# Norm folded into the cross attention's query product, two root sums on GpSimd, int8 rounding

## The chip, the cores and the metric

The kernel runs on all eight cores of one Trainium2 chip. Each core takes one of the eight sequences of the batch (256 tokens by 256 features) with a full set of weights, and no core waits for another. The metric is the device time of the slowest core in microseconds; less is better.

## The reference

One decoder layer in front-norm form, in float32. LN is the layer norm without weights.

```
x = x + hyperbolic_attention(LN(x))           # 16 heads of 16; distances by arccosh, softmax of -distance
x = x + cross_attention(LN(x), context)       # 16 heads, 77 context rows, biases on q, k, v and out
x = x + ffn(LN(x))                            # 8-bit activations, ternary weights:
                                              # linear 256->1024, depthwise conv of 3, silu, linear 1024->256

# cross attention, queries = LN(x)
q = queries @ Wq + bq ; k = ctx @ Wk + bk ; v = ctx @ Wv + bv
A = softmax(q k^T / sqrt(16)) ; out = (A v) @ Wo + bo

# second rounding of the ffn, one scale a token
scale = 127 / max(|h|) ; hq = round(h * scale) / scale
```

The second norm is LN of x after the first residual, x1 = x + Z Wo, where Z is the first attention's output before its output projection. Its rows need a mean and a standard deviation over the 256 features.

## The kernel before

The 256 tokens lie on the 128 partitions in two halves, tt = 0 and 1. The program is written out engine by engine, each engine's list in its own block, with semaphores between; the order in each list is fixed by hand. Nothing is planned by a program.

First attention. GROUPS = 8 groups, m = 0 to 7: 0 to 3 are the four head groups for the query half 0, 4 to 7 for half 1. For each, `pe_group` makes products of distances and inverses in PSUM, `dve_recip` and `dve_u` form U from them, `act_root` takes roots, `add_roots` (L976) adds two arrays of 128x1024, `act_ln` and `act_weights` make the softmax weights, and `pe_pv` multiplies with V. For groups 0 to 3 the sum is of two roots, and GpSimd makes it; for 4 to 7 (ONE_ROOT) it is U + sqrt(U(U+1)), whose argument `dve_x` makes (L602), and VectorE makes the sum. Then, for each half: `act_ot` or `dve_ot` copies the result out of PSUM, `pe_ob` transposes it, `dve_z` divides by the softmax sum, `pe_zT` and `dve_zT` transpose Z, and `pe_y` adds Z Wo onto x, which `pe_residual` has put into the bank: y, the first residual.

Second norm and queries. `dve_moments` takes mean and variance of y, `dve_x1b` keeps y + bo, GpSimd's `pool_rstd` (L241) takes the reciprocal root by a power, `dve_normalise` (L246) makes the normed rows XN, `pe_exT` (L410) and `dve_exT` (L640) transpose them, `pe_qx` (L414) multiplies with XWq and `dve_qx` (L644) adds the bias. `pe_kv` and `dve_kv` make keys KX and values VX of the context.

Cross attention. For each of four head groups b: scores `pe_sx`, the maximum `dve_max`, the subtraction `dve_less_max`, the exponential `act_px`, the transposes `pe_pT` with their copies on ScalarE or VectorE, and `pe_xo`. Between them stand, on VectorE, the cut of the rounded weights W1 and W2 to -1, 0, 1 (`dve_wcut`, L831), whose rounding and putting are GpSimd's (`pool_wround`, `pool_wput`).

`pe_warm` issues matmuls whose results nobody reads. In front of the last linear, Y (1024 features in four pairs of 128 columns) is scaled by a row (`scale_y`, L773) and rounded by adding and subtracting 12582912 to ZQ in bf16: pairs 0 and 2 on VectorE, pair 3 on ScalarE in two passes (`act_zq`, L957), pair 1 on GpSimd and VectorE. `pe_f` takes the pairs in the order 0, 2, 3, 1.

The order on VectorE around the change (L1143 on): last `dve_x`, `dve_ot(0)`, sums 4 and 5, `dve_z(0)`, sum 6, `dve_zT(0)`, sum 7, moments. On TensorE (L1235 on): pv 0 to 3, kv, `pe_ob(0)`, residual, transposes of Z, y(0), pv 4, transposes of the norm, pv 5, qx, pv 6, pv 7, scores.

## Time and profile before

| what | us |
|---|---|
| median of 3 runs (102.04 to 102.89) | 102.29 |
| the profiled execution | 102.32 |
| its span on the slowest core (core 2) | 100.3 |
| busy: TensorE, VectorE, ScalarE, GpSimd | 76.3, 74.6, 61.7, 36.2 |

The span runs from the first to the last instruction of the slowest core. Busy time is the time in which an engine had an instruction at work; two pipelined instructions on one engine overlap in the records, so that starts, not durations, tell the pace. A time "from issue to issue" is the difference of two starts. GpSimd's records are rougher than the others.

### The profile page before, as it was taken

To read this page: it belongs to the slowest core of one execution; us is meant where nothing else is said; L and a number is where in the kernel's file an instruction comes from. 1 tells how busy PE (TensorE), PEld (TensorE's weight loads), DVE (VectorE), ACT (ScalarE), POOL (GpSimd) and SP (SyncE) were. 2 spreads that over 40 slices of the span, in tenths; PEclk is the share of its full clock that TensorE was granted. 3 is DMA by queue.
4 is the path that set the end of the run, shared out by engine and by line. 5 is a ranking of instruction groups with operands and counts; after the bars stand their busy time and mean duration, and the time that the engine had idled before them with its cause. 6 is when DMAs were issued, how large, how long until landed. Compare 5 with 4: busy or idle time off the path is not lost.

```text
span 100.3 us, 1908 instructions; the slowest of 8 cores (98.5 to 100.3 us)
## 1 busy us (share of the span) xinstructions
PE 76.3 (76%) x752; PEld 56.4 (56%) x752; DVE 74.6 (74%) x167; ACT 61.7 (62%) x83; POOL 36.2 (36%) x36
## 2 busy tenths in 40 slices
PE   0099989949688179995879588899779499997650
...
DMA packets 4752, 5.21 MB, mean 52 GB/s; under 512 B 1083, under 2 KB 3976, under 8 KB 4744
## 3 DMA queue, kind: packets, MB, share of 16 engines
...
## 4 chain that ended last, share of the span: by engine, by line
PE 26%; POOL 18%; issue 17%; DVE 15%; DMA 14%; ACT 4%; SPq 2%; DVEq 1%; POOLq 0%
DMA Wst<-in_w 14%; POOL U L979 9%; PE pB L522 5%; POOL S L807 4%; DVE MX L652 3%; POOL S L812 2%; POOL S L809 2%; PE pB L418 2%; PE pB L255 2%; PE pA L474 2%; PE pA L507 2%; DVE S L774 2%; PE pA L438 2%; PE pB L363 2%; PE pA L431 2%
## 5 line engine op out<-in xcount | busy, mean ns | idle before, releaser
L343 PE MATMUL pA<-QKT 20*128 20x128 f32 x80 | 5.7, 424 | 5.2 <-DVE U L599 3.9
L979 POOL TENSOR_TENSOR U<-S,R 128x1024 f32<-128x1024 f32 x4 | 9.3, 2370 | 0.0
L343 PEld LDWEIGHTS pA<-QKT 20*128 20x128 f32 x80 | 4.3, 290 | 6.5 <-DVE U L599 4.8
L896 ACT ACTIVATE U<-S 128x2048 f32<-128x2048 f32 (+1 forms) x5 | 7.7, 1567 | 0.3
L892 ACT ACTIVATE S<-U 128x2048 f32<-128x2048 f32 x4 | 7.6, 1902 | 0.2 <-DVE U L979 0.2
L244 POOL TENSOR_TENSOR Ers<-Eve,minus_half 128x1 f32<-128x1 f32 x2 | 1.1, 556 | 17.8 <-DVE Eve L234 17.8
L255 PE MATMUL pB<-ident,XN 128*128 128x128 f32 x8 | 2.4, 402 | 6.3 <-DVE XN L701 5.2
L807 POOL TENSOR_SCALAR S<-Wst 128x1024 f32<-128x1024 f32 x1 | 3.6, 3635 | 9.2 <-DMA Wst<-in_w 9.2
L774 POOL TENSOR_TENSOR S<-S,E 128x512 f32<-128x512 f32 x1 | 1.4, 1372 | 15.1 <-ACT E L949 15.1
L841 POOL TENSOR_SCALAR W<-Wst 128x2048 bf16<-128x2048 f32 x2 | 3.8, 1900 | 8.3 <-DVE Wst L835 8.3
L901 ACT ACTIVATE R<-R 128x308 f32<-128x308 f32 x8 | 3.5, 456 | 4.8 <-DVE R L657 4.8
L273 PE MATMUL pB<-Wqk,XNT 128*128 128x512 f32 x8 | 5.9, 903 | 0.0
L363 PE MATMUL pB<-U,V 128*32 128x128 f32 x128 | 5.8, 336 | 0.0
L589 DVE TENSOR_SCALAR U<-pA 128x1024 f32<-128x1024 f32 x4 | 4.9, 1218 | 1.2 <-PE pA L343 1.2
L438 PE MATMUL pA<-ident,R 128*77 128x128 f32 x32 | 5.5, 316 | 0.2
L909 ACT ACTIVATE PXT<-pA 77x512 f32<-77x512 f32 x6 | 3.5, 590 | 3.4 <-PE pA L438 3.4
L522 PE MATMUL pB<-U,S 128*128 128x256 f32 x24 | 5.5, 379 | 0.0
L438 PEld LDWEIGHTS pA<-ident,R 128*77 128x77 f32 x32 | 4.4, 174 | 1.5 <-ACT R L901 1.3
L255 PEld LDWEIGHTS pB<-ident,XN 128*128 128x128 f32 x8 | 1.1, 188 | 7.4 <-issue 5.0
L554 DVE TENSOR_REDUCE NRM<-R 128x32 f32<-128x512 f32 x2 | 1.4, 686 | 5.1 <-ACT R L851 5.1
L882 ACT ACTIVATE S<-U 128x1024 f32<-128x1024 f32 x4 | 4.2, 1052 | 1.4 <-DVE U L599 1.3
L363 PEld LDWEIGHTS pB<-U,V 128*32 128x32 f32 x128 | 4.6, 133 | 0.9 <-ACT U L896 0.4
...
## 6 DMA issues: line engine op xcount, KB each, us to landing
...
```

The source lines that it names most:

```text
L255: last = pe.transpose(bank[:, k * P:(k + 1) * P], src[:, tt, k * P:(k + 1) * P], ident[:, :])
L273: last = pe.matmul(pB[2 + tt][:, :], XNT[:, k, tt * P:(tt + 1) * P], Wqk[:, k, :], start=(k == 0), stop=(k == DK - 1))
L343: last = pe.matmul(banks[:, i, o:o + P], left[rows, kt * P:(kt + 1) * P], QKT[rows, c, 1, qh * P:(qh + 1) * P], start=True, stop=True)
L363: last = pe.matmul(pB[0][ROW * i:ROW * (i + 1), g * P:(g + 1) * P], V[:, kt, G * g + i, :], w[:, i, kt, :], start=(kt == 0), stop=(kt == T ...
L438: last = pe.transpose(pA[0:NS, b, j * P:(j + 1) * P], PX[:, tt, G * b + j, :], ident[:, :])
L522: last = pe.matmul(conv_bank(c), TAP[:, k, 2 * CONV_PAIRS.index(i) + c % 2, :], HC[:, c, k:k + T], start=(k == 0), stop=(k == TAPS - 1))
L589: v.tensor_scalar(group_of(U, m), inverses(m), RMAX, -2.0, ALU.min, ALU.mult).then_inc(rm_made, 1)
L807: g.tensor_scalar(half, part, 0.0, -2.0, ALU.min, ALU.mult).then_inc(abs_step, 1)
L882: a.activation(S[:, m, :], U[:, m, :], ACT.Sqrt)
L892: a.activation(S[:, m:m + n, :], U[:, m:m + n, :], ACT.Ln, bias=bias, scale=scale).then_inc(ln_made, n)
L896: a.activation(U[:, m:m + n, :], S[:, m:m + n, :], ACT.Exp, scale=-1.0 if m in ONE_ROOT else -2.0).then_inc(w_made, n)
L979: e.tensor_tensor(U[:, m, :], a[:, m, :], b[:, m, :], ALU.add).then_inc(made, 1)
```

## The change

The second norm is not applied to the rows any more. Its mean is folded into the weight: XWq is centred once over its input features (`pe_xq_sum`, `dve_centre_xq`), after which a mean in the input adds nothing. Its division by the standard deviation is moved behind the product: the bias goes in multiplied by the standard deviation (`pe_bq`, `act_bq`, `dve_std`, `pe_qx_b`), and the exponential's scale is a per-row value (`escale`), the reciprocal deviation over 4. The product itself is split: x1 XWq = x XWq + Z (Wo XWq), with x XWq from the transposed XNT that the first attention already has (`pe_qx_x`; XNT is x less its mean) and Wo XWq made once on the chip (`pe_woT`, `dve_woT`, `pe_wx`, `dve_wx`; `pe_qx_z`). Sums 4 and 6 go from VectorE to GpSimd. The scaled pairs 0, 2, 3 are written as int8 by VectorE and copied to bf16 by ScalarE. Three calls of `pe_warm` (eight matmuls) go, several steps change their places, and GpSimd's put no longer waits for the cut of W2.

```diff
-POOL_SUMS = (0, 1, 2, 3)
+POOL_SUMS = (0, 1, 2, 3, 4, 6)
-ACT_ZQ = 3
+ACT_ZQ = (0, 2, 3)
...
+        YI = U[:, 4, :].bitcast(I8)[:, 0:NC * T].rearrange("p (c t) -> p c t", c=NC)
...
-        def dve_normalise(v, s, tt):
...
+        def pool_std(g, tt):
+            n, one = norms["E"], slice(tt, tt + 1)
+            g.wait_ge(n["vareps"], tt + 1)
+            g.tensor_tensor(estd[:, one], n["ve"][:, one], half[:, one], ALU.pow).then_inc(std_made, 1)
+            g.tensor_tensor(n["rs"][:, one], n["ve"][:, one], minus_half[:, one], ALU.pow).then_inc(n["rstd"], 1)
+            g.wait_ge(n["rstd"], tt + 1)
+            g.tensor_scalar(escale[:, one], n["rs"][:, one], HD ** -0.5, None, ALU.mult).then_inc(escale_made, 1)
...
+        def zT_bank(tt):
+            return (pA[:, 3, 0:D], pB[0][:, 0:D])[tt]
...
-        def pe_exT(pe, tt):
...
-        def pe_qx(pe, tt):
...
+        def pe_woT(pe):
+            pe.wait_ge(late_in, 16 * 6)
+            for k in range(DK):
+                for j in range(DK):
+                    o = (k * DK + j) * P
+                    last = pe.transpose(pB[1][:, o:o + P], Wo[:, j, k * P:(k + 1) * P], ident[:, :])
+            last.then_inc(wot_full, 1)
+        def pe_bq(pe):
+            pe.wait_ge(bq_in, 16)
+            for o in range(DK):
+                last = pe.matmul(pA[:, 1, o * P:(o + 1) * P], bqk[:, 0, o:o + 1].broadcast_to([P, P]), ident[:, :], start=True, stop=True)
+            last.then_inc(bq_full, 1)
+        def pe_xq_sum(pe):
+            pe.wait_ge(u_made, GROUPS)
+            for k in range(DK):
+                last = pe.matmul(pA[:, 1, 0:D], ones[:, :], XWq[:, k, :], start=(k == 0), stop=(k == DK - 1))
+            last.then_inc(xq_sum, 1)
+        def pe_wx(pe):
+            pe.wait_ge(wot_read, 1)
+            pe.wait_ge(xq_centred, DK)
+            for i in range(DK):
+                for k in range(DK):
+                    last = pe.matmul(pA[:, 2, i * D:(i + 1) * D], WoT[:, k, i * P:(i + 1) * P], XWq[:, k, :], start=(k == 0), stop=(k == DK - 1))
+            last.then_inc(wx_full, 1)
...
+        def pe_qx_x(pe, tt):
...
+                    pe.matmul(qx_bank(tt, o), XWq[:, k, o * P:(o + 1) * P], XNT[:, k, tt * P:(tt + 1) * P], start=(k == 0), stop=False)
+        def pe_qx_z(pe, tt):
+            pe.wait_ge(wx_read, 1)
+            pe.wait_ge(zT_read, tt + 1)
...
+                    pe.matmul(qx_bank(tt, o), WoXq[:, k, o * P:(o + 1) * P], ZT[:, tt, k, :], start=False, stop=False)
+        def pe_qx_b(pe, tt):
+            pe.wait_ge(std_put, tt + 1)
...
+                last = pe.matmul(qx_bank(tt, o), BQ[:, o * P:(o + 1) * P], STD[:, tt, :], start=False, stop=True)
...
+        def dve_woT(v):
+            v.wait_ge(wot_full, 1)
+            v.tensor_copy(flat(WoT), pB[1]).then_inc(wot_read, 1)
+        def dve_centre_xq(v):
+            v.wait_ge(xq_sum, 1)
+            for k in range(DK):
+                v.scalar_tensor_tensor(out=XWq[:, k, :], in0=pA[:, 1, 0:D], scalar=-1.0 / D, in1=XWq[:, k, :], op0=ALU.mult, op1=ALU.add).then_inc(xq_centred, 1)
+        def dve_wx(v):
+            v.wait_ge(wx_full, 1)
+            v.tensor_copy(flat(WoXq), pA[:, 2, :]).then_inc(wx_read, 1)
+        def dve_std(v, tt):
+            v.wait_ge(std_made, tt + 1)
+            v.tensor_scalar(STD[:, tt, :], ident[:, :], estd[:, tt:tt + 1], None, ALU.mult).then_inc(std_put, 1)
...
-            a.activation(p, p, ACT.Exp, scale=HD ** -0.5).then_inc(px_made, 1)
+            a.activation(p, p, ACT.Exp, scale=escale[:, tt:tt + 1]).then_inc(px_made, 1)
...
+        def dve_yi(v, i):
+            v.tensor_tensor(YI[:, 2 * i:2 * i + 2, :], Y[:, 2 * i:2 * i + 2, :], pB[1][:, 0:T].unsqueeze(1).broadcast_to([P, 2, T]), ALU.mult).then_inc(yi_made, 1)
...
+            a.activation(ZQ[:, 2 * i:2 * i + 2, :], YI[:, 2 * i:2 * i + 2, :], ACT.Copy).then_inc(zq_made_a, 1)
...
@@ block.gpsimd
-            pool_rstd(g, "E", (0,))
+            g.wait_ge(half_set, 1)
+            pool_std(g, 0)
             g.wait_ge(last_sum_made, len(DVE_SUMS))
             for i in range(2):
                 pool_wround(g, i)
             pool_taps(g)
-            pool_rstd(g, "E", (1,))
-            g.wait_ge(w_cut[1], 2)
+            pool_std(g, 1)
             for i in range(2):
                 pool_wput(g, i)
@@ block.scalar
             a.dma_start(ident[:, :], ident_d).then_inc(id_in, 16)
+            a.dma_start(bqk[:, :, :], xbqk).then_inc(bq_in, 16)
...
                 act_xT(a, tt)
+            act_bq(a)
@@ block.vector
             dve_x(v, GROUPS - 1)
+            add_roots(v, NG + 1, last_sum_made)
+            dve_woT(v)
+            dve_centre_xq(v)
             dve_ot(v, 0)
-            add_roots(v, NG, last_sum_made)
-            add_roots(v, NG + 1, last_sum_made)
+            add_roots(v, NG + 3, last_sum_made)
+            dve_wx(v)
             dve_z(v, 0)
-            add_roots(v, NG + 2, last_sum_made)
             dve_zT(v, 0)
-            add_roots(v, NG + 3, last_sum_made)
             v.wait_ge(y_full, 1)
             dve_moments(v, "E", (0,))
+            dve_kx(v)
+            dve_std(v, 0)
             dve_x1b(v, 0)
-            dve_normalise(v, "E", 0)
-            dve_exT(v, 0)
-            dve_kv(v)
             dve_qx(v, 0)
-            dve_max(v, 0, 0)
-            dve_max(v, 0, 1)
+            dve_vx(v)
+            for b in range(NG):
+                dve_max(v, 0, b)
+            for b in (0, 1):
+                dve_less_max(v, 0, b)
             dve_z(v, 1)
-            dve_less_max(v, 0, 0)
+            dve_less_max(v, 0, 2)
             dve_zT(v, 1)
-            dve_less_max(v, 0, 1)
-            dve_max(v, 0, 2)
-            dve_less_max(v, 0, 2)
+            dve_less_max(v, 0, 3)
+            for n in range(2):
+                dve_wcut(v, 0, n)
             v.wait_ge(y_full, TT)
             dve_moments(v, "E", (1,))
             dve_x1b(v, 1)
-            dve_max(v, 0, 3)
-            dve_normalise(v, "E", 1)
-            dve_less_max(v, 0, 3)
-            dve_exT(v, 1)
-            for n in range(2):
-                dve_wcut(v, 0, n)
-            dve_qx(v, 1)
-            dve_wcut(v, 1, 0)
-            dve_softmax(v, 1)
-            dve_wcut(v, 1, 1)
+            dve_std(v, 1)
+            dve_qx(v, 1)
+            dve_softmax(v, 1)
+            for n in range(2):
+                dve_wcut(v, 1, n)
@@ block.tensor
                 pe_xT(pe, tt)
+            pe_bq(pe)
...
             pe_wtot(pe)
+            pe_woT(pe)
             for m in range(NG):
                 pe_pv(pe, m)
+            pe_xq_sum(pe)
             pe_kv(pe)
+            pe_wx(pe)
             pe_ob(pe, 0)
-            pe.wait_ge(u_made, GROUPS)
-            pe.wait_ge(late_in, 16 * 6)
             pe_residual(pe, y_bank(0), X, 0)
-            pe_warm(pe, 3, pA[:, 3, :], ident_b)
             pe_zT(pe, 0)
-            pe_warm(pe, 3, pA[:, 3, :], ident_b)
             pe_y(pe, 0)
+            pe_qx_x(pe, 0)
             pe_residual(pe, y_bank(1), X, 1)
-            pe_warm(pe, 2, pA[:, 3, :], ident_b)
-            pe_pv(pe, NG)
-            pe_exT(pe, 0)
-            pe_pv(pe, NG + 1)
-            pe_qx(pe, 0)
-            pe_pv(pe, NG + 2)
-            pe_pv(pe, NG + 3)
+            pe_qx_z(pe, 0)
+            for m in (NG, NG + 1):
+                pe_pv(pe, m)
+            pe_qx_b(pe, 0)
             for b in range(NG):
                 pe_sx(pe, 0, b)
+            for m in (NG + 2, NG + 3):
+                pe_pv(pe, m)
+            pe_qx_x(pe, 1)
             pe_ob(pe, 1)
+            pe_pT(pe, 0, 0)
             pe_zT(pe, 1)
+            pe_pT(pe, 0, 1)
             pe_y(pe, 1)
-            for b in (0, 1):
+            pe_qx_z(pe, 1)
+            for b in (2, 3):
                 pe_pT(pe, 0, b)
-            pe_exT(pe, 1)
-            pe_pT(pe, 0, 2)
-            pe_qx(pe, 1)
-            pe_pT(pe, 0, 3)
+            pe_qx_b(pe, 1)
```

## Rows read from the trace of the kernel before

**Rows 1.** VectorE's timeline, 42 to 65 us: start, duration, engine, line, operation, form, count.

```profile
42.09 1.22 DVE L606 SCALAR_TENSOR_TENSOR S<-U 128x1024 f32<-128x1024 f32 x1
43.23 0.68 DVE L620 COPY OT<-pB 128x512 f32<-128x512 f32 x1
43.83 2.35 DVE L979 TENSOR_TENSOR U<-U,S 128x1024 f32<-128x1024 f32 x2
46.10 0.25 DVE L626 RECIPROCAL RZ<-pB 128x16 f32<-128x16 f32 x1
...
47.86 0.42 DVE L638 COPY ZT<-pB 128x256 f32<-128x256 f32 x1
...
49.50 0.43 DVE L226 BATCH_NORM_STATS2 Est<-pA 128x6 f32<-128x256 f32 x1
...
56.32 0.25 DVE L626 RECIPROCAL RZ<-pB 128x16 f32<-128x16 f32 x1
...
64.00 0.61 DVE L647 TENSOR_SCALAR QX<-pB,bqk 128x128 f32<-128x128 f32 x2
```

**Rows 2.** TensorE's timeline, 39 to 66 us.

```profile
39.59 2.49 PE L363 MATMUL pB<-U,V 128*32 128x128 f32 x48
42.02 1.11 PE L396 MATMUL pB<-CT,XWkv 128*128 128x77 f32 x8
42.97 1.03 PE L398 MATMUL pB<-XWkv,CT 128*77 128x256 f32 x4
43.97 0.66 PE L371 MATMUL pB<-ident,OT 128*128 128x128 f32 x4
...
48.33 1.13 PE L386 MATMUL pA<-Wo,ZT 128*128 128x256 f32 x4 [0.38 <-DVE ZT L638]
...
52.58 1.16 PE L418 MATMUL pB<-EXNT,XWq 128*128 128x128 f32 x8
53.66 1.12 PE L363 MATMUL pB<-U,V 128*32 128x128 f32 x32
54.71 0.88 PE L431 MATMUL pA<-KX,QX 32*128 32x154 f32 x16
...
58.03 1.47 PE L386 MATMUL pB<-Wo,ZT 128*128 128x256 f32 x4 [0.52 <-DVE ZT L638]
...
64.66 1.27 PE L431 MATMUL pA<-KX,QX 32*128 32x154 f32 x16 [0.27 <-DVE QX L647]
```

**Rows 3.** ScalarE's timeline, the last four roots and the logarithm behind them.

```profile
40.93 3.90 ACT L879 ACTIVATE S<-S 128x1024 f32<-128x1024 f32 x4
...
46.28 1.91 ACT L892 ACTIVATE S<-U 128x2048 f32<-128x2048 f32 x1 [0.15 <-DVE U L979]
```

**Rows 4.** Busy time by window: PE, PEld, DVE, ACT, POOL, then granted clock, DMA share, GB/s.

```profile
58.00:60.00 2.00, 1.97 (x8) 1.66 (x9) 1.66 (x4) 0.46 (x1) 0.00 (x0) 0.67 0.00 0
```

**Rows 5.** TensorE's timeline near the start: the query and key projection.

```profile
6.36 5.86 PE L273 MATMUL pB<-Wqk,XNT 128*128 128x512 f32 x8
```

**Rows 6.** GpSimd's timeline, and the instructions of line 812 with min/median/max in ns.

```profile
25.84 9.35 POOL L979 TENSOR_TENSOR U<-S,R 128x1024 f32<-128x1024 f32 x4
50.42 0.56 POOL L244 TENSOR_TENSOR Ers<-Eve,minus_half 128x1 f32<-128x1 f32 x1 [15.23 <-DVE Eve L234]
93.76 1.37 POOL L774 TENSOR_TENSOR S<-S,E 128x512 f32<-128x512 f32 x1 [15.11 <-ACT E L949]
L812 POOL TENSOR_TENSOR S<-S x3: 457/733/1278, 23.3 to 25.4; 128x512 f32<-128x512 f32 x1, 128x256 f32<-128x256 f32 x1, 128x128 f32<-128x128 f32 x1
```

**Rows 7.** VectorE's timeline behind the second softmax.

```profile
68.58 0.68 DVE L835 TENSOR_SCALAR Wst<-Wst 128x1024 f32<-128x1024 f32 x1
```

**Rows 8.** Timeline of all engines at the end, 92 to 97 us.

```profile
93.57 0.43 DVE L782 TENSOR_SCALAR U<-S 128x512 bf16<-128x512 f32 x1
...
94.63 0.72 ACT L961 ACTIVATE S<-S,plus_round 128x512 f32<-128x512 f32 x1 [0.95 <-DVE S L774]
95.23 0.76 DVE L782 TENSOR_SCALAR U<-S 128x512 bf16<-128x512 f32 x2
95.71 1.50 PE L546 MATMUL pB<-W,U 128*128 128x256 bf16 x12 [0.97 <-DVE U L782]
```

More of the change, by code:

```diff
@@ L24 @@
 BF16 = mybir.dt.bfloat16
+I8 = mybir.dt.int8
 NCORES = 8
@@ L81, in layer @@
         Wqk = sb("Wqk", [P, DK, 2 * D])
-        Wv, Wo = sb("Wv", [P, DK, D]), sb("Wo", [P, DK, D])
+        Wv, Wo, WoT = (sb(s, [P, DK, D]) for s in ("Wv", "Wo", "WoT"))
+        WoXq = sb("WoXq", [P, DK, D])
+        BQ = sb("BQ", [P, D])
+        half = sb("half", [P, TT])
         XWq, XWo = sb("XWq", [P, DK, D]), sb("XWo", [P, DK, D])
@@ L121, in layer @@
         X1B = sb("X1B", [P, TT, D])
-        EXNT = sb("EXNT", [P, TT, DK, P])
+        estd, escale = sb("estd", [P, TT]), sb("escale", [P, TT])
+        STD = sb("STD", [P, TT, P])
         QX = sb("QX", [P, TT, DK, P])
@@ L327, in pe_group @@
             qh, c = divmod(m, NG)
+            if m == 0:
+                pe.wait_ge(bq_read, 1)
             if qh == 0:
@@ new lines, in pe_wx, with qx_bank @@
+        def pe_wx(pe):
[5 more added lines that the diff above has]
+            last.then_inc(wx_full, 1)
+        def qx_bank(tt, o):
+            bank = ((pB[2], pA[:, 3, :]), (pB[3], pB[2]))[tt][o]
+            return bank[:, D:D + P]
+        def pe_qx_x(pe, tt):
+            pe.wait_ge(*((w_mean, 1) if tt == 0 else (kv_read, 5)))
+            if tt == 0:
+                pe.wait_ge(zT_read, 1)
+            else:
+                pe.wait_ge(qx_read, DK)
@@ L416, in pe_qx @@
             for o in range(DK):
                 for k in range(DK):
-                    last = pe.matmul(pB[2 + tt][:, D + o * P:D + (o + 1) * P], XWq[:, k, o * P:(o + 1) * P], EXNT[:, tt, k, :], start=(k == 0), stop=(k == DK - 1))
+                    pe.matmul(qx_bank(tt, o), XWq[:, k, o * P:(o + 1) * P], XNT[:, k, tt * P:(tt + 1) * P], start=(k == 0), stop=False)
+        def pe_qx_z(pe, tt):
+            pe.wait_ge(wx_read, 1)
+            pe.wait_ge(zT_read, tt + 1)
+            for o in range(DK):
+                for k in range(DK):
+                    pe.matmul(qx_bank(tt, o), WoXq[:, k, o * P:(o + 1) * P], ZT[:, tt, k, :], start=False, stop=False)
@@ L419, in pe_qx @@
+        def pe_qx_b(pe, tt):
+            pe.wait_ge(std_put, tt + 1)
+            for o in range(DK):
+                last = pe.matmul(qx_bank(tt, o), BQ[:, o * P:(o + 1) * P], STD[:, tt, :], start=False, stop=True)
             last.then_inc(qx_full, 1)
@@ L425, in pe_sx @@
                 pe.wait_ge(x1b_made, 1)
+                pe.wait_ge(wx_read, 1)
                 pe.wait_ge(kv_read, 5)
@@ L606, in dve_x, with dve_kx @@
             v.scalar_tensor_tensor(out=S[:, m, :], in0=U[:, m, :], scalar=1.0, in1=U[:, m, :], op0=ALU.add, op1=ALU.mult).then_inc(u_x, 1)
-        def dve_kv(v):
+        def dve_woT(v):
[3 more added lines that the diff above has]
+            v.wait_ge(xq_sum, 1)
+            for k in range(DK):
+                v.scalar_tensor_tensor(out=XWq[:, k, :], in0=pA[:, 1, 0:D], scalar=-1.0 / D, in1=XWq[:, k, :], op0=ALU.mult, op1=ALU.add).then_inc(xq_centred, 1)
+        def dve_wx(v):
+            v.wait_ge(wx_full, 1)
+            v.tensor_copy(flat(WoXq), pA[:, 2, :]).then_inc(wx_read, 1)
+        def dve_kx(v):
             v.wait_ge(kv_full, 1)
+            v.wait_ge(bq_in, 16)
             for o in range(DK):
@@ L885, in act_ln @@
         def act_ln(a, m, n):
-            if m in POOL_SUMS:
-                a.wait_ge(sum_made, POOL_SUMS.index(m + n - 1) + 1)
-            else:
-                a.wait_ge(last_sum_made, DVE_SUMS.index(m + n - 1) + 1)
+            for j in range(m, m + n):
+                if j in POOL_SUMS:
+                    a.wait_ge(sum_made, POOL_SUMS.index(j) + 1)
+                else:
+                    a.wait_ge(last_sum_made, DVE_SUMS.index(j) + 1)
             bias, scale = (1.0, 2.0) if m in ONE_ROOT else (0.0, 1.0)
@@ L996, in layer @@
         DVE_PAIRS = [i for i in range(NC // 2) if i not in CONV_PAIRS]
-        DVE_YZ = [0, ACT_ZQ, 2]
-        DVE_ZQ = [i for i in ZQ_ORDER if i != ACT_ZQ]
         @block.sync
@@ L1035, in _ @@
             g.memset(plus_round[:, :], ROUND).then_inc(c_set, 1)
+            g.memset(half[:, :], 0.5).then_inc(half_set, 1)
             g.wait_ge(id_in, 16)
@@ L1114, in _ @@
             act_row(a, zr2_full, pB[2], zrow, zr_read)
-            act_zq(a)
+            for i in ACT_ZQ:
+                act_zq(a, i)
             out_half(a, 1)
@@ L1210, in _ @@
             v.wait_ge(zr_full, 1)
-            scale_y(v, 0, pB[1][:, 0:T], yz_made)
-            dve_zq(v, 0)
-            scale_y(v, ACT_ZQ, pB[1][:, 0:T], yz_made)
-            scale_y(v, 2, pB[1][:, 0:T], yz_made)
-            dve_zq(v, 2)
-            dve_zq(v, 1)
+            for i in ACT_ZQ:
+                dve_yi(v, i)
+            for i in POOL_YZ:
+                dve_zq(v, i)
             for tt in halves:
```

59 lines of the change are left out of this document (25 added, 34 removed).

## The prediction

> **What bounds the kernel now.** I read the page's chain of waits first. From 35 us to 50 us it shows one piece called "issue", so there it names nothing, and I went to the timelines of the engines. From 20 to 50 us VectorE has hardly a gap: it works through the group products, the last of the x(x+1) forms (42.09), the copy of OT, the four root sums that are its own, then z(0) and the transposed Z [rows 1]. ScalarE runs beside it and is as full: its four roots end at 44.83, it loads a table and waits only 0.15 us for VectorE's second sum, to start its logarithms at 46.28 [rows 3]. TensorE is busy at 39.59 to 44 us, then mostly waits [rows 2]. From 50 us on no engine is full. The order in which TensorE and VectorE take the two halves of the cross attention sets the time: y(0) is done at 49.46, the first scores start at 54.71, y(1) at 58.03, the second scores at 64.66 [rows 2]. From the second scores to the end every step waits for the one before it, so what is late at 64.66 is late at the end.
>
> I count against the profiled execution: 102.32 us, span 100.3, so 2.0 us lie outside the span. The median of the runs, 102.29, is the same for this purpose.
>
> **Start: the bias row.** pe_bq puts two matmuls of 128 columns between the transposes of X and the query-key projection. The projection's eight passes of 512 columns take 5.86 us, 0.73 us each [rows 5]; a pass of 128 columns is a quarter, 0.18, and two f32 matmuls are four passes: 0.7 us. Everything up to 50 us hangs on that projection, since VectorE's queue is full from its results on. Bounds: 0, if the engine would have waited there anyway, and 1.4 if each small pass costs twice its share or its small transfer, now second on ScalarE's queue, comes late. I take **+0.7**. ScalarE's extra copy of that row (128x256, under 0.5 us) and the 0.4 us of one more transfer to issue lie in its idle time before 10 us. SP's queue has one transfer less; its landing times decide nothing here.
>
> **42 to 51 us: the weight product.** I leave the 0.7 out of the clock times that follow. The two sums that go to GpSimd take 1.14 us each from VectorE's queue (issue to issue, 43.83 to 46.10 for two) and 2.34 us each on GpSimd (9.35 for four) [rows 1, 6]. Root 4 is ready at 41.9, a quarter into ScalarE's 3.90 us [rows 3], so GpSimd has sum 4 at 44.3 and sum 6 at 46.7; ScalarE wants the first at 46.1 and the second at 50. So ScalarE gains no more than its 0.15 us wait.
>
> VectorE after x(7), from 43.23: sum 5 until 44.37; the copy of WoT, 128x512 as OT's, 0.60 more, 44.97; two centring passes of 128x256, 0.33 + 0.42 as the ZT copy's form, 45.7; OT, 0.60, 46.3; sum 7, 47.45 [rows 1]. TensorE: its transposes of Wo (four, 0.66 by the OT transposes; 1.3 at the low clock) stand ahead of the values' product, which now ends near 42.8 and not 42.08; the column sums of XWq are four passes of 256 columns, 1.0, so 43.8; kv, 42.02 to 43.97, is 1.95, so 45.75; the product WoT x XWq is eight passes of 256 columns, twice the 1.13 us of y less the pipelining, 2.1, so **47.85** [rows 2]. It needs both centred halves (45.7), so both of its inputs come at about the same time and it can't start sooner. The transposes for z(0), in front of it before, now stand behind it: 0.66, 48.5. z(0) 0.70, its transposes 0.45, the copy 0.42, y 1.13: y(0) is done at 51.3 against 49.46 [rows 1, 2]: **1.85 late**.
>
> **51 to 56 us: first scores.** Gone are normalise, two transposes and the copy to EXNT. Instead TensorE has, behind y(0): the X part of qx 1.08, the residual 0.43, the Z part 1.08, pv(4) and pv(5) 1.05, the bias part 0.55; then the copies to QX, 0.62 [rows 2]. From 51.15 that is 55.35 and, with the copies, **56.1** for the scores. Before, they started at 54.71, held by pv(7) in front of them: +1.4. The standard deviation is hidden: statistics to the end of the power took 49.50 to 50.98, 1.5 us [rows 1, 6], which gives 52.8, and the diagonal, a 128x128 pass of 0.2 to 0.6 us that no row shows, stands behind the four small KX passes and is ready by 53.9; its turn comes at 54.8. The reciprocal power and the 1/4 factor are for the exponentials alone, near 59.
>
> **56 to 66 us: second scores.** pv(6) and pv(7) stand behind the first scores: 56.1 + 0.8 + 1.05 = 57.95. Then the X part for half 1, 1.08, transposes for z(1) 0.66: 59.65; z(1) starts at 59.7 against 56.32 [rows 1]. z 0.70, transposes 0.45, copy 0.42, y(1) 1.1: 62.45. The Z part 1.08 and two pT groups (four transposes each, 1.1 by the same form) come ahead of the bias part 0.55, with the copies 0.62 [rows 1]: scores at **65.85** against 64.66, **+1.2**. The diagonal for half 1 (statistics behind two weight cuts of 0.60, then 1.5 as above) is ready at 64.5, just as its matmul's turn comes, so the cover there is thin. This lateness is smaller than at z(1), since from y(1) to the scores the old way took 5.1 us (59.5 to 64.66) and the new one 3.4, and because I let y(1) run at the full clock, 1.1 us; in the old order TensorE had been idle before and its granted clock fell from 2.4 to 1.2 GHz, a mean of 0.67 of full speed at 58 to 60 us, and y(1) took 1.47 [rows 2, 4]. With the warm-up matmuls gone, the same may happen again: 0.35 to 0.6 more.
>
> **66 to 71 us: the weight cut.** Before, one half of W2's cut ran while VectorE waited for the scores and the other after the softmax, 0.68 us at 68.58, ahead of the copies of PXT [rows 7]. Now both stand there. 0.60 more ahead of the copies that the last products wait for; ScalarE's share of these copies is no later, so I take a little off: **+0.5**, between 0.1 and 0.7. GpSimd's put of W1 now starts before W2 is cut; neither is needed before 81 us and the end.
>
> **End.** Before: three scalings, the rounding of 2 at 95.23, then TensorE's last twelve passes, 95.71 to 97.0 [rows 8]. Now VectorE makes three int8 tiles (0.65 each, from the 0.7 us before 93.57 on: the last at 94.9) and ScalarE copies each to bf16, 0.62 to 0.72, one after the other from 93.7: 95.6. The third is followed by eight passes, 0.9: 96.55, **-0.45**. Bounds: an 8-bit write at twice the cost gives +0.5; -0.8 if copies overlap fully.
>
> **Sum.** 0.7 + 1.2 + 0.5 - 0.45 = +1.95: 102.32 + 1.95 = **104.3 us**. With the bounds (0 to 1.4, 0.4 to 2.0, 0.1 to 0.7, -0.8 to 0.5) its own range is 102.6 to 105.6.
>
> **Rival 1, contention of VectorE and GpSimd: 106.8 to 109.** Sum 4 on GpSimd becomes ready at 41.9 to 42.0, x(7) on VectorE starts at 42.09, sums 5 and 7 follow beside GpSimd's 4.7 us [rows 1, 3, 6]. No row shows a two-input SBUF operation on VectorE beside one on GpSimd. The nearest is at the end: GpSimd's 128x512 product at 93.76 starts inside VectorE's SBUF-to-SBUF rounding (93.57 to 94.00) and takes 1.37 us, while the same size of sum, alone, takes 1.28 [rows 6, 8]. That fits an operation that is held until the other ends. If it is so and x(7) comes first, sum 5 waits for sum 4 (until 45.6 instead of 43.2) and sum 7 for sum 6: z(0) is 2.4 us later than above, 106.8 in all. If GpSimd comes first, x(7) itself waits until 44.4, sum 5 until 47.9, and y(0) is 4.4 later: 108.7. The Trainium skill (SBUF — State Buffer, SBUF: two separate sides) states it as an exclusive lock: a VectorE instruction with two SBUF inputs and a GpSimd instruction that reads SBUF block each other for the whole instruction, and the first to start wins. By that rule this rival would be the outcome; the trace agrees only as far as the 0.09 us. Against: GpSimd's four sums at 25.84 disturbed nothing; but VectorE's work there has one operand in PSUM. Chance 0.3.
>
> **Rival 2, faster: 101.1.** The product is out of the way of z(0). Its place is TensorE at 45.7 to 47.85. If the clock rises sooner there, the transposes of Wo fit in an idle stretch before 39 us, and kv is over when the centring is, z(0) could start near 46.3 and the first scores at 54; all later steps keep their distance: 1.2 falls to -0.8, the bias row hides (0), the cut costs 0.1: -1.15. It decides from the point where the product ends before 46. The profile speaks against it: VectorE's own list ahead of z(0) ends at 47.45. Chance 0.12.
>
> **Rival 3, about no change: 102.3.** The parts are as above, but the bias row hides behind a transfer and the second half regains what the first lost: z(1) is not held by pv(7) as long. Sum 0 + 0.4 + 0.1 - 0.5. Chance 0.18.
>
> **Numbers.** Forecast 0.4, rivals 0.3, 0.12, 0.18. A change of under 1% (101.3 to 103.3) can't be told from none. Faster takes rival 2 for the most part: 0.12. Within 1%: rival 3 and the lowest part of the forecast: 0.2. Slower: 0.68. The range 101.4 to 107.8 leaves out half of rival 2, and of rival 1 its second form, about 0.2.
>
> **What would show it.** In the new trace: first query-key pass 0.7 later in the same place; WoXq's copy on VectorE near 48 to 49 (plus 0.7), y(0) 1.85 + 0.7 later than 49.46; first scores near 56.8, second near 66.5; no VectorE sum longer than 1.22 us, and no GpSimd sum longer than 2.4, else rival 1; f done 1.0 after the third int8 copy. If the product ends before z(0)'s transposes want TensorE, the forecast is wrong at its largest term.

## The result, and the profile after

The changed kernel takes 111.39 us (median of 4 runs, 110.85 to 112.17); the kernel before, on the same chip, 102.17 (101.68 to 102.89). The ratio is 1.0905, with a 95% interval of 1.0847 to 1.0963. Slower was right; 104.3 was wrong, and the range ended 3.6 us too low. Some executions run longer than the others of the same kernel, mostly with a lower granted clock on one die: the ratios leave them out, and the medians given for e1, e2, e4 and e9 hold one each. The profiled execution took 111.2 us, with a span of 109.1 on core 0, against 102.32 and 100.3.

VectorE's timeline of the changed kernel, core 0, from the last x(x+1) form on (start, duration, engine, line, operation, form, count, idle before and its releaser):

```profile
42.30 3.42 DVE L675 SCALAR_TENSOR_TENSOR S<-U 128x1024 f32<-128x1024 f32 x1
45.64 3.36 DVE L1074 TENSOR_TENSOR U<-U,S 128x1024 f32<-128x1024 f32 x1
48.93 0.68 DVE L680 COPY WoT<-pB 128x512 f32<-128x512 f32 x1
49.53 0.74 DVE L686 SCALAR_TENSOR_TENSOR XWq<-pA,XWq 128x256 f32<-128x256 f32 x2
...
54.20 0.69 DVE L691 COPY WoXq<-pA 128x512 f32<-128x512 f32 x1 [2.21 <-PE pA L456]
55.06 0.26 DVE L715 RECIPROCAL RZ<-pB 128x16 f32<-128x16 f32 x1 [0.16 <-PE pB L384]
```

The first two rows are x(7) and sum 5. Before, each took 1.22 [rows 1]; now 3.42 and 3.36, with no idle time in front of either. From the start of x(7) to the copy of WoT pass 6.63 us, where the prediction had 2.28.

Line 1074 in the same kernel and core, from 41 to 52 us (durations min/median/max in ns, first and last start):

```profile
L1074 POOL TENSOR_TENSOR U<-U,S x2: 2367/2846/3324, 42.3 to 44.6; 128x1024 f32<-128x1024 f32 x2
L1074 DVE TENSOR_TENSOR U<-U,S x2: 1210/2287/3364, 45.6 to 50.8; 128x1024 f32<-128x1024 f32 x2
```

GpSimd's sum 4 starts at 42.27, 0.03 us ahead of x(7), and takes its usual 2.37: until 44.6. x(7) then needs 1.1 more, and ends at 45.7. GpSimd's sum 6, issued at 44.6, takes 3.32: 1.0 of waiting for x(7) and 2.35 of work, until 47.9. Sum 5, issued at 45.64, ends at 49.0: it waits 2.3 and works 1.1. The two engines take turns, and each one's wait is part of its duration, so that the views of idle time show nothing of it.

TensorE's timeline of the changed kernel, core 0:

```profile
50.42 3.75 PE L456 MATMUL pA<-XWq,WoT 128*128 128x256 f32 x8 [4.58 <-DVE XWq L686]
53.96 1.06 PE L384 MATMUL pB<-ident,OT 128*128 128x128 f32 x4
...
56.84 1.13 PE L403 MATMUL pA<-Wo,ZT 128*128 128x256 f32 x4 [0.52 <-DVE ZT L727]
...
62.88 1.59 PE L500 MATMUL pA<-KX,QX 32*128 32x154 f32 x16 [1.00 <-DVE VX L704]
64.39 1.12 PE L376 MATMUL pB<-U,V 128*32 128x128 f32 x32
...
73.39 1.12 PE L500 MATMUL pA<-KX,QX 32*128 32x154 f32 x16 [0.58 <-DVE QX L738]
```

and its busy time by window (PE, PEld, DVE, ACT, POOL, then granted clock, DMA share, GB/s):

```profile
46.00:48.00 2.00, 0.00 (x0) 0.00 (x0) 2.00 (x1) 1.98 (x2) 1.92 (x1) 1.00 0.00 0
48.00:50.00 2.00, 0.00 (x0) 0.00 (x0) 2.00 (x4) 0.99 (x2) 0.00 (x0) 0.79 0.00 0
50.00:52.00 2.00, 1.58 (x4) 1.34 (x5) 2.00 (x3) 1.91 (x2) 0.00 (x0) 0.50 0.00 0
52.00:54.00 2.00, 2.00 (x7) 1.45 (x6) 0.00 (x0) 2.00 (x2) 0.00 (x0) 0.50 0.00 0
```

While VectorE is held, TensorE waits 4.58 us for the centred XWq. In that wait its granted clock goes from 1.00 to 0.50, from 2.4 to 1.2 GHz, and the weight product takes 3.75 us. The first scores start at 62.88 and the second at 73.39.

The eight cores show both sides of it at once. Spans and clocks of the changed kernel by core:

```profile
core 0: 109.1 us, clock 0.890
...
core 4: 103.9 us, clock 0.901
core 5: 106.7 us, clock 0.885
```

The timeline of core 4 in the same execution, in order of time:

```profile
41.96 1.22 DVE L675 SCALAR_TENSOR_TENSOR S<-U 128x1024 f32<-128x1024 f32 x1
...
42.15 6.55 POOL L1074 TENSOR_TENSOR U<-U,S 128x1024 f32<-128x1024 f32 x2 [6.47 <-ACT S L975]
...
43.10 3.38 DVE L1074 TENSOR_TENSOR U<-U,S 128x1024 f32<-128x1024 f32 x1
...
47.89 1.97 PE L456 MATMUL pA<-XWq,WoT 128*128 128x256 f32 x8 [1.40 <-DVE XWq L686]
```

Here x(7) started 0.19 us ahead of GpSimd, so it took 1.22 and only sum 5 was held. TensorE waited 1.40, its clock stayed up, and the same product took 1.97. Cores 2, 4 and 5 went this way (spans 105.7, 103.9, 106.7); on the other five GpSimd was first, and their spans are 108.0 to 109.1. The time is that of the slowest core, so one core on the bad side is enough. Core 5 shows how thin the second step is: its TensorE waited 2.57 us and the product took 3.21, where core 2 waited 2.49 and it took 1.97.

Core 2 shows a second place for the low clock. Its TensorE timeline:

```profile
47.98 1.97 PE L456 MATMUL pA<-XWq,WoT 128*128 128x256 f32 x8 [2.49 <-DVE XWq L686]
...
58.34 1.61 PE L500 MATMUL pA<-KX,QX 32*128 32x154 f32 x16 [1.00 <-DVE VX L704]
...
70.46 1.12 PE L500 MATMUL pA<-KX,QX 32*128 32x154 f32 x16 [0.58 <-DVE QX L738]
```

From its x(7) at 42.03 to the first scores it needs 16.31 us, as core 4 does (16.30), but from there to the second scores 12.12 where core 4 needs 10.38. Its granted clock is 0.54 from 60 to 62 us and 0.61 from 62 to 64, where core 4 has 1.00. Core 5 has the same (11.99, clock 0.50 from 62 to 64). What makes the clock fall there on two of eight cores is not shown.

**Where the 8.8 us of span went.** From x(7) to the first scores core 2 before took 12.62 us, core 0 after 20.58: 7.96 more. From there to the second scores 9.95 became 10.51, and the rest 35.6 became 35.7. x(7) itself stands at 42.30 against 42.09. That is 7.96 + 0.56 + 0.1 + 0.2 = 8.8. The 7.96 are 4.35 of held VectorE (6.63 less 2.28), 2.1 of low clock (from the product's start to the scores core 0 takes 12.46, core 4 10.37), and the remaining 1.5 is put down to the new chain itself (e11 measures it without the other two). The bias row hardly shows in this pair, because core 2 before was 1.0 us behind the median of its own cores at x(7); by the medians of the eight cores x(7) came at 41.07 before and at 42.17 after, 1.1 later.

### The profile page after: what moved, and what is told of

It is laid out like the page before. It is cut to its first block, busy times and chain, and to the rows that moved or that the text cites. A ratio compares the mean times of both kernels' runs of the same rounds, so it can differ in the third digit from the quotient of the medians.

```text
span 109.1 us, 1995 instructions; the slowest of 8 cores (103.9 to 109.1 us)
## 1 busy us (share of the span) xinstructions
PE 81.1 (74%) x784; PEld 61.6 (57%) x784; DVE 76.3 (70%) x165; ACT 62.8 (58%) x85; POOL 43.3 (40%) x43
## 4 chain that ended last, share of the span: by engine, by line
PE 41%; DVE 41%; ACT 5%; DMA 5%; issue 4%; DVEq 1%; POOL 1%; ACTq 0%
DVE U L668 7%; DVE U L658 6%; DVE S L675 5%; DMA bqk<-in_xbqk 5%; PE pB L591 5%; PE pA L456 3%; PE pB L284 3%; DVE U L1074 3%; PE pB L325 3%; DVE Wst L926 2%; PE pA L500 2%; PE pA L356 2%; PE pB L376 2%; PE pA L543 2%; PE pB L615 2%
## 5 line engine op out<-in xcount | busy, mean ns | idle before, releaser
L356 PE MATMUL pA<-QKT 20*128 20x128 f32 x80 | 5.2, 392 | 5.8 <-DVE U L668 4.5
L1074 POOL TENSOR_TENSOR U<-U,S 128x1024 f32<-128x1024 f32 x2 | 5.6, 2846 | 8.1 <-ACT S L975 8.1
L456 PE MATMUL pA<-XWq,WoT 128*128 128x256 f32 x8 | 3.8, 650 | 4.6 <-DVE XWq L686 4.6
L258 POOL TENSOR_TENSOR estd<-Eve,half 128x1 f32<-128x1 f32 x2 | 1.1, 566 | 14.8 <-DVE Eve L242 14.8
L675 DVE SCALAR_TENSOR_TENSOR S<-U 128x1024 f32<-128x1024 f32 x4 | 6.9, 1771 | 0.1
L999 ACT ACTIVATE R<-R,escale 128x308 f32<-128x308 f32 x8 | 4.1, 544 | 3.6 <-DVE R L748 3.6
L456 PEld LDWEIGHTS pA<-XWq,WoT 128*128 128x128 f32 x8 | 2.5, 330 | 5.5 <-DVE WoT L680 5.0
L1003 ACT ACTIVATE OT<-pB 128x512 f32<-128x512 f32 x1 | 0.6, 597 | 8.7 <-PE pB L376 8.7
L266 PE MATMUL pB<-ident,XN 128*128 128x128 f32 x4 | 1.3, 439 | 5.2 <-DVE XN L792 5.2
L668 DVE SCALAR_TENSOR_TENSOR U<-pA,U 128x1024 f32<-128x1024 f32 x4 | 4.9, 1225 | 0.1
```

The costliest lines, as they stand in the source:

```text
L356: last = pe.matmul(banks[:, i, o:o + P], left[rows, kt * P:(kt + 1) * P], QKT[rows, c, 1, qh * P:(qh + 1) * P], start=True, stop=True)
L456: last = pe.matmul(pA[:, 2, i * D:(i + 1) * D], WoT[:, k, i * P:(i + 1) * P], XWq[:, k, :], start=(k == 0), stop=(k == DK - 1))
L668: v.scalar_tensor_tensor(out=group_of(U, m), in0=distances(m), scalar=0.0, in1=group_of(U, m), op0=ALU.min, op1=ALU.mult).then_inc(u_made, 1)
L675: v.scalar_tensor_tensor(out=S[:, m, :], in0=U[:, m, :], scalar=1.0, in1=U[:, m, :], op0=ALU.add, op1=ALU.mult).then_inc(u_x, 1)
L999: a.activation(p, p, ACT.Exp, scale=escale[:, tt:tt + 1]).then_inc(px_made, 1)
L1074: e.tensor_tensor(U[:, m, :], a[:, m, :], b[:, m, :], ALU.add).then_inc(made, 1)
```

## The experiments

Theory A: the two sums on GpSimd and VectorE's operations with two SBUF inputs exclude each other, and the idle TensorE behind that loses its clock. Rival B: the loss is the fold's own (product in the path of z(0), bias row, more TensorE work between y(0) and the scores). Rival C: warm-ups that are gone.

**e1: all sums back on VectorE.**

```diff
-POOL_SUMS = (0, 1, 2, 3, 4, 6)
+POOL_SUMS = (0, 1, 2, 3)
...
             dve_x(v, GROUPS - 1)
+            add_roots(v, NG, last_sum_made)
             add_roots(v, NG + 1, last_sum_made)
...
             dve_ot(v, 0)
-            add_roots(v, NG + 3, last_sum_made)
+            add_roots(v, NG + 2, last_sum_made)
             dve_wx(v)
             dve_z(v, 0)
+            add_roots(v, NG + 3, last_sum_made)
```

> The changed kernel with all four late root sums back on VectorE (4 and 5 behind x(7), 6 ahead of WoXq's copy, 7 behind z(0)); GpSimd has no sum beside them. Theory A (VectorE and GpSimd block each other): x(7) takes 1.22 us again and not 3.42, sum 5 1.2 and not 3.36; z(0) comes near 50.5 and not 55.1, although VectorE has 2.3 us more of its own work, and the whole is 106 +- 1. Theory B (the weight product's place and TensorE's low clock cost the time, the sums are harmless): VectorE's queue is longer by 2.3 us, so the whole is 111 to 113.

Measured: 107.52 us, ratio 1.0518 (1.0455 to 1.0582) where the change as a whole has 1.0905. Taking two sums of VectorE's away had cost 3.9 us. VectorE and TensorE of its slowest core, 2:

```profile
42.96 1.22 DVE L675 SCALAR_TENSOR_TENSOR S<-U 128x1024 f32<-128x1024 f32 x1
44.10 2.35 DVE L1074 TENSOR_TENSOR U<-U,S 128x1024 f32<-128x1024 f32 x2
...
47.86 1.97 PE L456 MATMUL pA<-XWq,WoT 128*128 128x256 f32 x8 [1.69 <-DVE XWq L686]
...
58.74 1.59 PE L500 MATMUL pA<-KX,QX 32*128 32x154 f32 x16 [1.00 <-DVE VX L704]
```

Every sum is 1.22 again, TensorE waits 1.69, and the product has its 1.97. The time is 0.5 us above the expected 105 to 107. So the two sums on GpSimd cost about four of the nine, by contention and by the clock behind it; that is net of what they save, since with sum 4 on VectorE the product starts 4.90 us behind x(7), and 3.76 in e11, where the sums are on GpSimd and nothing is held. Five are left.

**e2: GpSimd waits until x(7) is made.**

```diff
             for m in POOL_SUMS:
+                if m == NG:
+                    g.wait_ge(u_x, len(ONE_ROOT))
                 add_roots(g, m, sum_made)
```

> The changed kernel, where GpSimd's sum 4 waits for x(7) on VectorE. Both sums stay on GpSimd. Theory A with first come, first served: x(7) 1.22 us on every core, sum 5 still held behind sum 4 (about 3.4 us); all cores look like the quick cores of the changed kernel (spans 103.9 to 106.7), total 107 to 108.5. If the two engines only shared bandwidth, or if the sums are harmless (theory B): no change from 111.4 within 1 us.

Measured: 106.44, ratio 1.0421 (1.0345 to 1.0496), a little below e1, with intervals that overlap. The expected 107 to 108.5 was missed, since sum 5 was mostly not held. VectorE and GpSimd in its timeline of core 5:

```profile
41.92 1.22 DVE L1074 TENSOR_TENSOR U<-U,S 128x1024 f32<-128x1024 f32 x1
42.09 6.57 POOL L1074 TENSOR_TENSOR U<-U,S 128x1024 f32<-128x1024 f32 x2 [8.48 <-DVE S L675]
```

and, with TensorE, of core 4:

```profile
43.44 5.66 POOL L1074 TENSOR_TENSOR U<-U,S 128x1024 f32<-128x1024 f32 x2 [7.23 <-DVE S L675]
...
43.59 3.29 DVE L1074 TENSOR_TENSOR U<-U,S 128x1024 f32<-128x1024 f32 x1 [0.23 <-ACT S L975]
...
48.28 3.75 PE L456 MATMUL pA<-XWq,WoT 128*128 128x256 f32 x8 [3.43 <-DVE XWq L686]
```

On core 5, as on six others, sum 5 starts right behind x(7), 0.17 us ahead of GpSimd, and takes 1.22; GpSimd waits. On core 4 sum 5 had to wait 0.23 us for its root, GpSimd came first by 0.15 us, and sum 5 took 3.29. TensorE then waited 3.43 us, and the product behind it took 3.75. That core has the longest span, 106.6; the others have 101.1 to 103.9. This execution took 108.61, the other three 105.84 to 107.03. From x(7) to the first scores core 4 needs 18.80 us, the others 14.13 to 14.84: 0.15 us at the start decide over 4 us.

**e3: the kernel before, with sums 4 and 6 on GpSimd and nothing else.** ScalarE's logarithms now wait for both engines' sums.

```diff
-POOL_SUMS = (0, 1, 2, 3)
+POOL_SUMS = (0, 1, 2, 3, 4, 6)
...
-            add_roots(v, NG, last_sum_made)
...
-            add_roots(v, NG + 2, last_sum_made)
```

> The kernel before with root sums 4 and 6 on GpSimd and nothing else. Theory A: x(7) or sum 5 is held for a GpSimd sum, ScalarE's logarithms start up to 2.8 us later, and the whole is 103.5 to 105.5. Theory B: VectorE is relieved of 2.3 us and nothing else moves; 101.5 to 102.3.

Measured: 104.51, ratio 1.0259 (1.0212 to 1.0306). The move alone makes the kernel before slower by 2.6 us. VectorE's timeline of its slowest core, 5:

```profile
42.38 3.42 DVE L606 SCALAR_TENSOR_TENSOR S<-U 128x1024 f32<-128x1024 f32 x1
45.72 0.68 DVE L620 COPY OT<-pB 128x512 f32<-128x512 f32 x1
46.33 2.77 DVE L980 TENSOR_TENSOR U<-U,S 128x1024 f32<-128x1024 f32 x1
```

The copy of OT, with its one input in PSUM, takes its 0.68 as before, and during it GpSimd's next sum begins; the operations with two SBUF inputs on either side are held. The three cores on which x(7) came first have spans of 99.0 to 99.8, the other five 100.9 to 102.4.

**e4 and e8: fourteen warm-up matmuls ahead of the product.** One kernel: timed as e4, its trace taken as e8.

```diff
             pe_kv(pe)
+            pe_warm(pe, 14, pA[:, 3, :], ident_b)
             pe_wx(pe)
```

> The changed kernel with fourteen warm-up matmuls (bf16, 128x512) between kv and the weight product, in TensorE's idle stretch of 4.6 us. If TensorE's low clock behind that stretch is a cost of its own, the product takes 2.0 us and not 3.75, the transposes and the residual behind it half as long as now, and the whole is 2 to 2.8 us less, near 109. If the clock is no cost, 111.4 stays.

> The changed kernel with fourteen warm-up matmuls between kv and the weight product, once more, for its trace. If the low clock is what makes the product 3.75 us long, it takes 2.0 us here with a granted clock of 1.0 in its stretch. As the whole gained only 0.6 us in the timed runs, either the product still runs at the low clock or the gain is given back at z(0).

Measured: 110.77, ratio 1.0844 (1.0782 to 1.0906); the interval overlaps with that of the change, and the traced execution took 111.32. The expected 2 to 2.8 us less did not come. TensorE's timeline of e8, core 0:

```profile
45.15 3.19 PE L273 MATMUL pA<-ident_b 128*128 128x512 bf16 x14
50.17 1.97 PE L456 MATMUL pA<-XWq,WoT 128*128 128x256 f32 x8 [1.84 <-DVE XWq L686]
...
60.54 1.45 PE L500 MATMUL pA<-KX,QX 32*128 32x154 f32 x16 [1.00 <-DVE VX L704]
61.92 1.94 PE L376 MATMUL pB<-U,V 128*32 128x128 f32 x32
63.79 1.93 PE L472 MATMUL pB<-XNT,XWq 128*128 128x128 f32 x8
```

and two of its windows:

```profile
62.00:64.00 2.00, 2.00 (x33) 1.58 (x34) 1.74 (x5) 0.08 (x1) 2.00 (x3) 0.50 0.00 0
64.00:66.00 2.00, 2.00 (x13) 2.00 (x14) 0.00 (x0) 1.40 (x3) 1.09 (x2) 0.64 0.01 4
```

The product is at 1.97 and the first scores come 18.50 us behind x(7) (42.04 on this core) instead of 20.58. Then the clock falls in another place. In the windows from 62 to 66 us it is 0.50 and 0.64 here and 1.00 on core 0 of the change, pv(6) with pv(7) takes 1.94 instead of 1.12, and the second scores come 11.96 behind the first instead of 10.51. Of 2.1 gained, 1.45 are given back on this core. Five of the eight cores go this way (second scores 11.9 to 12.0 behind the first); on cores 5, 6 and 7 they come 10.4 to 10.5 behind, and the gain is kept. As the clock falls in the same steps on cores 2 and 5 of the change, which has no warm-ups here, the fall is not shown to come from the added matmuls. So the low clock makes the product long, but what the whole kernel would gain without it is not measured.

Of rival C: the eight warm-ups that went were not put back. In e1 and e11, without them, the product takes 1.96 to 1.97 and y(1) 1.13 on all eight cores, so there they are not missed.

**e5: the bias row alone, on the kernel before.** Its result is made and not used.

```diff
                 pe_xT(pe, tt)
+            pe_bq(pe)
...
                 act_xT(a, tt)
+            act_bq(a)
```

> The kernel before with the bias row alone: its small transfer on ScalarE's queue, two matmuls between the transposes of X and the query-key projection, and ScalarE's copy of the row, which nothing uses afterwards. In the changed kernel the projection starts near 7.8 us and not 6.4 to 7.6. If the row lies on the path, the whole is 0.7 to 1.3 us slower (102.8 to 103.4); if TensorE would have waited there anyway, 102.1 within 0.3.

Measured: ratio 1.0105 (1.0063 to 1.0146), +1.07 us, from two executions, 103.13 and 103.51. TensorE near the start, in e5 (core 2):

```profile
7.08 1.23 PE L418 MATMUL pA<-ident,bqk 128*128 128x128 f32 x4 [0.27 <-DMA bqk<-in_xbqk]
8.10 5.82 PE L275 MATMUL pB<-Wqk,XNT 128*128 128x512 f32 x8
```

The four small passes hold the engine 1.02 us, a quarter microsecond each and not the 0.18 predicted, and there are 0.27 us of waiting for the small transfer.

**e6: the 8-bit rounding alone, on the kernel before.**

```diff
+        def dve_yi(v, i):
+            v.tensor_tensor(YI[:, 2 * i:2 * i + 2, :], Y[:, 2 * i:2 * i + 2, :], pB[1][:, 0:T].unsqueeze(1).broadcast_to([P, 2, T]), ALU.mult).then_inc(yi_made, 1)
...
+            a.activation(ZQ[:, 2 * i:2 * i + 2, :], YI[:, 2 * i:2 * i + 2, :], ACT.Copy).then_inc(zq_made_a, 1)
```

> The kernel before with the int8 rounding alone (VectorE writes pairs 0, 2 and 3 as int8, ScalarE copies them to bf16). By the changed kernel's trace the last passes end 3.5 us behind the first scaling and not 4.2, so 0.4 to 0.8 us less than before: 101.3 to 101.7. If that gain belongs to the changed kernel's other timing, no change.

Measured: ratio 0.992 (0.9873 to 0.9967), 0.8 us faster: small, but the interval is clear of 1. Timeline of its slowest core at the end:

```profile
93.84 1.88 DVE L779 TENSOR_TENSOR U<-S,pB 128x512 int8<-128x512 f32 x3 [0.68 <-PE pB L487]
...
94.57 1.82 ACT L962 ACTIVATE U<-U 128x512 bf16<-128x512 int8 x3
94.75 1.27 POOL L776 TENSOR_TENSOR S<-S,E 128x512 f32<-128x512 f32 x1 [15.12 <-ACT E L951]
```

Three writes in 1.88 and three copies in 1.82, overlapped: an 8-bit output costs VectorE what an f32 one does. This part is the only one tried alone that pays, and this kernel is the only one here that is faster than the kernel before.

**e7 and e10: the fold with e1's order and three repairs.** One kernel, run twice; e7 gave a time of 106.0 and no ratio. The bias row goes behind the values' product, VX ahead of the copies of QX, and half of W2's cut ahead of the second softmax.

```diff
             pe_v(pe)
+            pe_bq(pe)
...
             dve_x1b(v, 0)
+            dve_vx(v)
             dve_qx(v, 0)
-            dve_vx(v)
...
             dve_qx(v, 1)
+            dve_wcut(v, 1, 0)
             dve_softmax(v, 1)
-            for n in range(2):
-                dve_wcut(v, 1, n)
+            dve_wcut(v, 1, 1)
```

> The changed kernel with all four late sums on VectorE, the bias row behind the values' product instead of ahead of the projection, VX ahead of the copies to QX, and one half of W2's cut back ahead of the second softmax. Against the run with the sums back alone (107.5) each of the three should give what it costs: bias row 0.7 to 1.1, VX 0.4 to 0.6, the cut 0.5; 105.2 to 106. What is left above 102.1 is then the fold's own work on the path, 3 to 4 us. If the three are not on the path, 107.5 stays.

> The same kernel as the repaired one (sums back on VectorE, bias row behind the values' product, VX ahead of the QX copies, half of W2's cut ahead of the second softmax), for more undisturbed runs: 105.5 to 106.3 if its one undisturbed run of 106.0 stands.

Measured (e10): 106.47, ratio 1.0428 (1.0355 to 1.0501) against e1's 1.0518; the intervals overlap. In e1 and in the change TensorE's first scores wait 1.00 us, last for VX; in e10 they wait 0.58, last for QX. By the medians the repairs bring 1 us of the expected 1.5 to 2.3, and the fold is still 4% slower with no contention in it.

**e9: the weight product behind y(0), on top of e10.**

```diff
             pe_kv(pe)
-            pe_wx(pe)
             pe_ob(pe, 0)
...
             pe_y(pe, 0)
+            pe_wx(pe)
             pe_qx_x(pe, 0)
```

VectorE's centring goes behind zT(0), and its copy of WoXq behind KX.

> The repaired kernel, with the weight product moved behind y(0) on TensorE, and the centring and its copy behind z(0) and y(0) on VectorE. If the product costs because z(0) and y(0) stand behind it (a step of the prediction, 1.85 us), y(0) comes about 1.5 to 2 us sooner and the whole falls by about as much, to 104.3. If it costs because TensorE's 2 us of work lie on the path wherever they stand, since the Z part needs it, the time is that of the repaired kernel or up to 0.8 us more: 106 to 106.8.

Measured: 108.89, ratio 1.0648 (1.0562 to 1.0734), by the ratios 2.2 us slower than e10; neither of the two expected times came. TensorE of its slowest core, 4:

```profile
50.72 2.08 PE L403 MATMUL pA<-Wo,ZT 128*128 128x256 f32 x4 [0.92 <-DVE ZT L727]
52.59 3.62 PE L456 MATMUL pA<-XWq,WoT 128*128 128x256 f32 x8
```

y(0) ends only 0.8 us earlier behind x(7) (10.05 against 10.86), since without the product TensorE stands waiting in front of it, and the granted clock from 50 to 56 us is 0.50. The product costs 3.4 from issue to issue behind y(0) instead of 1.8 ahead of z(0), and it is in the path either way. What this place would cost at the full clock is not shown.

**e11: sums 4 and 6 on GpSimd, but in VectorE's pause.** e7's three repairs; GpSimd's sum 4 waits until VectorE has made sum 5, and VectorE's sum 7 stands behind z(0). Between sums 5 and 7 VectorE then has only operations that read PSUM.

```diff
             for m in POOL_SUMS:
+                if m == NG:
+                    g.wait_ge(last_sum_made, 1)
                 add_roots(g, m, sum_made)
...
-            add_roots(v, NG + 3, last_sum_made)
             dve_wx(v)
             dve_z(v, 0)
+            add_roots(v, NG + 3, last_sum_made)
```

> The repaired kernel with sums 4 and 6 on GpSimd as in the changed kernel, but kept apart from VectorE's: sum 4 starts only when VectorE has x(7) and sum 5 behind it, and VectorE's sum 7 stands behind z(0), when GpSimd is through. If only the overlap of two-input work costs, no VectorE sum is longer than 1.25 us, z(0) comes 1.1 us sooner than with the sums on VectorE, and the whole is 104.7 to 105.3. If GpSimd's sums cost by themselves (being twice as long, they hold back ScalarE's logarithms), it is no better than the repaired kernel.

Measured: 104.88 (104.75 to 105.06 in 5 runs), ratio 1.0293 (1.0236 to 1.0349): the best of the folded kernels. The timeline of its slowest core, 7, in order of time:

```profile
42.68 1.22 DVE L675 SCALAR_TENSOR_TENSOR S<-U 128x1024 f32<-128x1024 f32 x1
43.82 1.22 DVE L1074 TENSOR_TENSOR U<-U,S 128x1024 f32<-128x1024 f32 x1
...
45.11 4.67 POOL L1074 TENSOR_TENSOR U<-U,S 128x1024 f32<-128x1024 f32 x2 [11.09 <-DVE U L1074]
...
46.44 1.97 PE L456 MATMUL pA<-XWq,WoT 128*128 128x256 f32 x8 [0.37 <-DVE XWq L686]
...
56.90 1.33 PE L500 MATMUL pA<-KX,QX 32*128 32x154 f32 x14 [0.58 <-DVE QX L738]
```

All sums have their lone durations, on all eight cores, and the time lies in the expected 104.7 to 105.3. This is the course that the prediction had described: the product is over 5.7 us behind x(7)'s start (48.41 - 42.68; predicted 47.85 - 42.09, 5.8), and the first scores come 14.22 behind it (predicted 14.0, before 12.62). y(0) ends 9.73 behind it, where the forecast had 9.2 and the kernel before 7.37; from there to the scores it is 4.5, where the forecast had 4.8. Without contention the fold costs about 3 us, and that with the 8-bit rounding's 0.8 in its favour and the bias row off the start.

A kernel that folds half 1 alone, or that leaves the normed rows where they were and takes something else of the change, was not tried.

## Why the prediction was wrong

**Bias row, +0.7.** Right in kind and within its bounds: 1.07 in e5 and 1.1 by the medians of x(7) in the change.

**Two sums leave VectorE's queue, at no cost.** This is the step that failed. It took sum 5 and x(7) at 1.14 us each, issue to issue, beside GpSimd; each took 3.3. Rival 1 had the mechanism with its bounds: "if GpSimd comes first, x(7) itself waits until 44.4, sum 5 until 47.9". On core 0 x(7) waited until 44.6 and sum 5 until 47.9, and VectorE's list was 4.35 us late where the rival said 4.4. What speaks for the rival was in the rows: the 0.09 us by which a GpSimd product of 128x512 outlasted the lone size when it began inside VectorE's SBUF rounding. In the change, where that rounding is gone from beside it, the same product takes 1.27 instead of 1.37 [rows 6]. That rounding has a single SBUF input, so it is a neighbour of the pair in question and not the pair itself. It was 0.09 us of evidence for an exclusion against no row that spoke for free overlap, since the four sums at 25.84 ran beside operations with an operand in PSUM; the chance of 0.3 was too low. By the prediction's own reading sum 4 was ready at 41.9 to 42.0 and x(7) started at 42.09, so that with eight cores and the slowest counting, the worse form was likely to turn up on some core; it did on five of eight. The Trainium skill (SBUF — State Buffer, SBUF: two separate sides) has the pair as an exclusive lock for the whole instruction, taken by the one that starts first; the traces agree on all eight cores of the change, of e2 and of e3, by margins down to 0.02 us (core 1 of the change: GpSimd at 42.34, x(7) at 42.36).

**TensorE at its full clock for the product.** It failed as well, behind the first. The forecast had z(0) and the product close together; with VectorE held, TensorE was idle for 4.58 us and took 2.1 us more from the product to the scores. The Trainium skill (TensorE: Matmul & The Clock Gate, HAM oscillation — how this bites in real kernels) tells of the same course, in which matmuls that wait for their data in between start again at the low clock; the trace agrees, with 3.75 us behind the wait against 1.97. It makes up 2.1 of the 2.7 us by which even the rival's worse form, 108.7, was short of the median. In e1 and e11, with 0 to 1.7 us of idle time in front of it, the product took 1.96 to 1.97 on all eight cores; on core 4 of e2, with 3.43, it took 3.75. The prediction had named a loss of clock, but for y(1), at 0.35 to 0.6; y(1) ran at 1.13 in the changed kernel, as the sum had it. On cores 2 and 5 the clock did fall between the two scores, ahead of y(1), and cost 1.5 to 1.7 us there.

**First scores, +1.4.** Close where there is no contention: 1.5 left over in the change, and 1.6 in e11, but in part by luck. y(0), forecast 1.85 late, is 2.36 late in e11 (9.73 against 7.37), and the stretch behind it is shorter than forecast. One step in it was missed: the first scores need VX, which now stands behind the copies of QX, and wait 0.42 us longer for it (1.00 against 0.58 in e10).

**Second scores, +1.2.** The term was mis-sized. The distance from first to second scores was to shrink from 9.95 to 9.75; it is 10.51. Of the 0.76 missing, 0.7 is one row: the sixteen score matmuls keep TensorE for 1.51 us (62.88 to 64.39), where the step took the 0.8 of the kernel before [rows 2]. There they followed pv(7) without a wait (54.71 to 55.52); in the changed kernel they follow one of 1.00 us, in e11 one of 0.58, and take 1.4 to 1.5 on every core of both (on core 0 of the change at a granted clock of 1.00). What slows them was not tried, and stays open.

**Weight cut, +0.5.** Right: from the second scores to the end of the second attention's last product it is 7.11 us against 6.57, +0.5.

**End, -0.45.** Right in sign and near its bound: from there to VectorE's output pass (97.03 before, 105.63 after) 25.1 against 25.8, -0.7, and e6 alone gives -0.8. The last passes of the kernel before end at 97.2 by their row (95.71 and 1.50 [rows 8]) and not at 97.0; from 97.2 the forecast's own steps give -0.65.

**Rivals 2 and 3.** Neither happened. Even in e11, with both of the new kernel's stalls gone, the product ends 5.7 us behind x(7), as the forecast had it, not "before 46".

**The sum.** The bounds of the four terms, added up, give -0.3 to +4.6 us, so 102.0 to 106.9, and not the 102.6 to 105.6 that the prediction gives as its own range; the 111.39 lies outside both. The clock times in between are added with slips of up to 0.15 us: the first scores are reckoned "from 51.15", but it is from the 51.3 of y(0) that the terms give the 56.1.

Together: the forecast's terms came to 1.95 us; with their measured sizes (1.1, 1.5 + 0.56, 0.5, -0.7) they come to 3.0. The other 6.2 of the 9.2 us are the held VectorE (4.35) and the clock behind it (2.1), which are 0.25 over; they were read on single cores and the 9.2 from medians of the whole program.
